# One decoder layer on one core: spectra turned by 90 degrees, channel sums within the vector products, first inverse moved

**Profile.** How to read it: one execution, slowest core, us unless ns; L and a number is a source line. 1 busy time by engine, 2 the same in 40 slices (tenths; PEclk the granted TensorE clock), 3 DMA queues, 4 the chain that set the end, 5 groups by cost and what they waited for, 6 DMA issues and landing times.

```text
span 242.1 us, 3644 instructions
## 1 busy us (share of the span) xinstructions
PE 190.0 (78%) x1109; PEld 99.1 (41%) x1114; DVE 182.7 (75%) x589; ACT 149.7 (62%) x258; POOL 79.6 (33%) x118
## 2 busy tenths in 40 slices
PE   7887799799988999799959979967898541155960
PEld 2343124336543566355526544733443210022960
DVE  5499995888787677968431396976678999788993
ACT  2653636748667566767873110155998997899643
POOL 5002113142155411671286130082001699000184
PEclk9999758999997999999999997999999796559997
DMA  2906412830074000000000001110000000000014
GB/s 75 286 16 140 120 67 81 158 106 2 24 152 112 0 5 0 5 4 2 3 0 0 3 0 36 46 27 3 0 3 0 0 0 0 0 0 0 3 40 134
DMA packets 7381, 10.01 MB, mean 41 GB/s; under 512 B 1034, under 2 KB 5214, under 8 KB 7074
## 3 DMA queue, kind: packets, MB, share of 16 engines
q1 hardware_dynamic: 7105, 9.70, 15.5%
q10 hardware_dynamic: 256, 0.08, 0.1%
HBM read 7.45 MB, written 2.24 MB: 40 GB/s over the span
## 4 chain that ended last, share of the span: by engine, by line
PE 42%; DVE 32%; issue 11%; POOL 6%; ACT 6%; DMA 2%; POOLq 0%; DVEq 0%; ACTq 0%
PE ps L1264 7%; PE ps L1286 6%; DVE masked L827 6%; PE ps L1508 5%; PE ps L1242 3%; POOL rstd L499 3%; DVE amax L1121 3%; DVE stats L844 3%; PE ps L1299 2%; ACT early_w L787 2%; DVE early_x L1148 2%; DVE early_p L1185 2%; PE ps L1310 2%; DVE early_q L1126 2%; PE ps L1353 2%
## 5 line engine op out<-in xcount | busy, mean ns | idle before, releaser
L827 DVE CUSTOM_DVE_ANT_0 masked<-ps,maskf 128x128 bf16<-128x128 f32 (+3 forms) x128 | 57.1, 486 | 16.8 <-PE ps L1286 16.3
L587 ACT ACTIVATE early_p<-ps 128x384 f32<-128x384 f32 (+1 forms) x96 | 47.7, 524 | 23.4 <-PE ps L1242 13.3
L1286 PE MATMUL ps<-kstack,early_q 96*128 96x128 bf16 (+3 forms) x128 | 34.1, 323 | 7.5 <-DVE mpos L827 6.8
L533 POOL TENSOR_SCALAR_AFFINE_SELECT early_p<-early_p 128x512 f32<-128x512 f32 (+1 forms) x24 | 19.0, 794 | 56.2 <-ACT early_p L587 56.2
L1508 PE MATMUL ps<-early_z,wT 128*128 128x512 f32 x48 | 23.1, 637 | 4.0 <-ACT early_p L753 3.1
L1264 PE MATMUL ps<-early_p,vaug 128*32 128x512 f32 (+3 forms) x256 | 23.9, 470 | 2.0 <-POOL early_p L533 2.0
L1221 PE MATMUL ps<-warm 128*128 128x512 bf16 x62 | 18.7, 440 | 6.8 <-ACT early_x L790 5.1
L1242 PE MATMUL ps<-early_q,kstack 99*128 99x512 bf16 (+1 forms) x64 | 22.5, 367 | 0.7 <-ACT early_q L687 0.4
L494 POOL TENSOR_SCALAR veps<-mv 128x4 f32<-128x4 f32 x11 | 4.3, 395 | 53.8 <-DVE mv L847 53.5
L1286 PEld LDWEIGHTS ps<-kstack,early_q 96*128 96x128 bf16 x128 | 11.2, 103 | 24.0 <-DVE mpos L827 18.2
L1508 PEld LDWEIGHTS ps<-early_z,wT 128*128 128x128 f32 x48 | 9.2, 198 | 16.9 <-issue 8.2
(11 more groups left out here) (193 smaller groups left out, 411.9 us busy)
## 6 DMA issues: line engine op xcount, KB each, us to landing
early_q<-q_parts SPq DMA_DIRECT2D x18, 128.0 KB, 4.0
q_parts<-q SPq DMA_DIRECT2D x9, 128.0 KB, 1.7
early_xT<-in_xT_dram SPq DMA_DIRECT2D x4, 256.0 KB, 3.6
out_dram<-early_z SPq DMA_DIRECT2D x3, 256.0 KB, 2.3
wraw<-in_ffn_dram SPq DMA_DIRECT2D x1, 576.0 KB, 3.5
early_x<-in_dft_dram SPq DMA_DIRECT2D x2, 256.0 KB, 4.2
early_x<-in_idft_dram SPq DMA_DIRECT2D x1, 512.0 KB, 3.9
shift<-wrapped_weights SPq DMA_DIRECT2D x1, 480.0 KB, 3.7
```

What stands on the lines that cost most here:

```text
L533: g.affine_select(out=v, in_=v, compare_op=ALU.is_ge, fill=0.0, base=0, pattern=pattern, channel_multiplier=-1).then_inc(probs_ready, 1)
L587: s.activation(probs[:, n % RING, 0:w], ps[:, n % AHEAD, 0:w], ACT.Exp, scale=SCALE).then_inc(exp_done, 1)
L827: ins = v.tensor_tensor_reduce(masked[m % 2][:, j * w:(j + 1) * w], ps[:, 3 + m % 2, j * w:(j + 1) * w], maskf[:, T - w:T], 1.0, LOWEST, A ...
L1286: last = mm(o, qstack[b % 3][0:NS, h0 + h, P * t:P * (t + 1)], kstack[b % 3][0:NS, 0:w], start=True, stop=True)
```

**Timings so far.**

- time, median of 3 runs: 243.81 us (241.6 to 244.0)
- profiled execution, its own time: 243.86 us
- profiled execution, span of the trace: 242.1 us
- mean granted TensorE clock: 0.916
- PE busy: 190.0 us (78%), 1109 matmuls
- DVE busy: 182.7 us (75%), 589 instructions
- ACT busy: 149.7 us (62%)
- POOL busy: 79.6 us (33%)
- chain that ended last: PE 42%, DVE 32%, issue 11%, POOL 6%, ACT 6%, DMA 2%

**Reference program.**

```python
# after x = layernorm(x + attention(x)), per sequence of T = 512 rows
q = (queries @ Wq + bq);  k = (keys @ Wk + bk);  v = (values @ Wv + bv)   # k, v padded to 512 rows
qf, kf = rfft(qt), rfft(kt)
c = qf.real * kf.real + 1j * -(qf.imag * kf.imag)
corr = irfft(c, n=Lq)
mean_value = mean(corr, axis=(1, 2))            # over all channels
weights, delay = top_k(mean_value, 12)
tmp_corr = softmax(weights)
gathered = v at (delay + arange(L)) % L
agg = einsum('bk,bkhdl->bhdl', tmp_corr, gathered)
x = layernorm(x + agg @ Wo + bo)
```

**Change tried.** Forward spectra swap their two operands: the result has frequencies on the partitions and channels along the row, four tiles of 128 by 128. The context's spectra are made in the same layout. DVE's product becomes four reducing products, one for each tile, whose sums over the row are the spectrum's entries; the matmuls against ones (freq_sum) and ACT's copy go away, and the one term that they added for frequency zero is made once, ahead, as a job of its own (ctx_dc), and is the initial value of the first reduction. In the loop POOL's inverse root, add_bo and add_bp take other slots. In the tail the first inverse is split in an odd half, ahead of the last turn, and an even half, ahead of the last projection; the largest delays of group 0 come before the normalisation and part of its weights before the last product. The residual put of the last projection is made within the loop's last units; warm matmuls stand at other points. The diff, cut to its core (functions moved without a change are left out):

```diff
@@ -58,7 +58,6 @@
 
 
 PE_SLOTS = {
-    2: [("freq_sum", -2)],
     4: [("heads_out", -1, 1)],
     7: [("attn_turn", -1)],
     10: [("attn_proj", -1)],
@@ -68,15 +67,15 @@
     17: [("heads_out", 0, 0)],
     22: [("freq", -1)],
 }
-PE_ONCE = {26: [("ctx_kT",)], 28: [("ctx_kq",)], 30: [("ctx_z", 0)], 54: [("ctx_z", 1)], 75: [("ctx_vT",)], 78: [("ctx_z", 2)],
+PE_ONCE = {26: [("ctx_kT",)], 28: [("ctx_kq",)], 30: [("ctx_z", 0)], 35: [("ctx_dc",)], 54: [("ctx_z", 1)], 75: [("ctx_vT",)], 78: [("ctx_z", 2)],
            80: [("ctx_vo",)], 83: [("ctx_z", 3)], 90: [("w_turn", 0)], 92: [("w_turn", 1)], 93: [("w_turn", 2)]}
 FREQ_TILES = {20: [0], 21: [1], 22: [2, 3]}
 NHALF = NT // 2
+PUT_AT = ALL_UNITS - 4
 TH = T // 2
 ROWS_AT = {5: 1} | {SLOTS * k - 9: k for k in range(2, HALVES)}
 
 ACT_SLOTS = {
-    3: [("freq_sum", -2)],
     8: [("attn_turn", -1)],
     9: [("q", 2)],
...
@@ -95,14 +94,14 @@
     13: [("k", 2)],
     15: [("k_last", 2)],
     18: [("heads_out", 0, 0)],
-    23: [("freq", -1)],
+    0: [("freq", -2)],
 }
-DVE_ONCE = {29: [("context_sums",)]} | {n: [("weights", i)] for i, n in enumerate((74, 76, 78, 80, 82, 86, 88))}
+DVE_ONCE = {29: [("context_sums",)], ALL_UNITS - 1: [("freq", B - 2)]} | {n: [("weights", i)] for i, n in enumerate((74, 76, 78, 80, 82, 86, 88))}
 POOL_SLOTS = {
-    11: [("q_third", 2), ("inv_std", -1)],
+    8: [("add_bp", 0)],
+    12: [("q_third", 2), ("inv_std", -1)],
     18: [("fold", -1)],
-    19: [("add_bo", -1)],
-    20: [("add_bp", 0)],
+    20: [("add_bo", -1)],
 }
 
 
@@ -128,8 +127,7 @@
 BESIDE = {(0, 0): ("spread", 6), (0, 1): ("spread", 7), (0, 3): ("q", 1), (0, 6): ("v", 0), (0, 9): ("k", 1),
           (1, 0): ("first_rows",)}
 START_JOBS = FIRST_JOBS + list(BESIDE.values())
-TAIL_JOBS = [("freq_sum", B - 2), ("heads_out", B - 1, 1), ("attn_turn", B - 1), ("attn_proj", B - 1), ("inverse", 0), ("freq", B - 1),
-             ("freq_sum", B - 1), ("inverse", 1)]
+TAIL_JOBS = [("heads_out", B - 1, 1), ("attn_turn", B - 1), ("inverse", 0), ("attn_proj", B - 1), ("freq", B - 1), ("inverse", 1)]
 DELAY_GROUPS = [range(B - 1), range(B - 1, B)]
 MISC = START_JOBS + [j for n in range(ALL_UNITS) for j in pe_jobs(n)] + TAIL_JOBS
 ORDER = {j: n for n, j in enumerate(MISC)}
@@ -151,7 +149,7 @@
             else:
                 banks.append(other)
                 other = other if held else 13 - other
-    return banks + [6, 7, 6, 4, 7, 6, 7, 6]
+    return banks + [7, 6, 5, 4, 6, 6]
 
 
...
@@ -629,9 +628,9 @@
                     if job[1] >= 1:
                         act.wait_ge(misc_filled, ORDER[("attn_proj", job[1] - 1)] + 1)
                     s.activation(attnT[:, :], src, ACT.Copy).then_inc(freed(job), 1)
-                elif kind == "freq_sum":
+                elif kind == "ctx_dc":
                     landed(act, job)
-                    s.activation(spec[:, :, job[1]], src[:, 0:NT], ACT.Copy).then_inc(freed(job), 1)
+                    s.activation(dc[:, :], src[:, 0:B], ACT.Copy).then_inc(freed(job), 1)
                 elif kind == "ctx_vT":
                     landed(act, job)
                     act.wait_ge(s_cw, 48)
...
                 elif kind == "ctx_z":
                     landed(act, job)
-                    s.activation(zT[:, job[1], :], src, ACT.Copy).then_inc(freed(job), 1)
+                    s.activation(zf[:, job[1]].rearrange("p f c -> p (f c)"), src, ACT.Copy).then_inc(freed(job), 1)
                 elif kind == "ctx_vo":
                     landed(act, job)
                     s.activation(vo[:, :, :], src[0:SHIFT_ROWS, :].rearrange("p (b c) -> p b c", b=B), ACT.Copy)\
@@ -724,11 +723,8 @@
                 act.wait_ge(top_made, g + 1)
                 s.activation(ecorr[0:n, :], corr[0:n, :], ACT.Exp, bias=ntop[0:n, 0:1]).then_inc(ecorr_made, 1)
 
-            for job in TAIL_JOBS:
-                if job == ("inverse", 0):
-                    delay_exp(0)
-                else:
-                    side(job)
+            side(TAIL_JOBS[1])
+            delay_exp(0)
             delay_exp(1)
 
...
@@ -898,9 +894,14 @@
                 elif kind == "freq":
                     b = job[1]
                     landed(dve, job)
+                    done(dve, ("ctx_z", b))
+                    done(dve, ("ctx_dc",))
                     if b >= 1:
-                        dve.wait_ge(misc_filled, ORDER[("freq_sum", b - 1)] + 1)
-                    v.tensor_tensor(prod[:, :], src, zT[:, b, :], ALU.mult).then_inc(freed(job), 1)
+                        done(dve, ("freq", b - 1))
+                    for f in range(NT):
+                        ins = v.tensor_tensor_reduce(prod[:, P * f:P * (f + 1)], src[:, P * f:P * (f + 1)], zf[:, b, f, :], 1.0,
+                                                     dc[:, b:b + 1] if f == 0 else 0.0, ALU.mult, ALU.add, accum_out=spec[:, f, b:b + 1])
+                    ins.then_inc(freed(job), 1)
 
             def k_last(b):
 
@@ -979,9 +980,10 @@
             def inverse_sums(g):
 
                 n = len(DELAY_GROUPS[g])
+                src = bank(("inverse", g))
+                dve.wait_ge(odd_filled, g + 1)
+                link(v.tensor_copy(codd[0:n, :], ps[0:n, 3, TH:T]))
                 landed(dve, ("inverse", g))
-                src = bank(("inverse", g))
-                link(v.tensor_copy(codd[0:n, :], src[0:n, TH:T]))
                 if g > 0:
                     dve.wait_ge(ecorr_made, g)
...
@@ -1010,12 +1012,45 @@
                         side(("k", 1))
                     if unit == (1, 5):
                         k_last(1)
-            side(TAIL_JOBS[1])
+            def largest_delays(g):
+
+                n = len(DELAY_GROUPS[g])
...
-            side(TAIL_JOBS[1])
+            side(TAIL_JOBS[0])
+            inverse_sums(0)
-            inverse_sums(0)
+            largest_delays(0)
...
-            largest_delays(0)
+            delay_weights(0)
             side(("freq", B - 1))
-            delay_weights(0)
+            finish_weights(0)
             inverse_sums(1)
             largest_delays(1)
             delay_weights(1)
+            finish_weights(1)
 
 
...
@@ -1292,13 +1300,32 @@
                     waits_for_bank(ORDER[job])
                     pe.wait_ge(s_dft, 16)
                 for t in tiles:
-                    odd, half = divmod(t, NHALF)
-                    if half == 0:
+                    odd = t // NHALF
+                    if t % NHALF == 0:
                         pe.wait_ge(fold_made, 2 * job[1] + odd + 1)
-                    f = slice(odd * TH, (odd + 1) * TH)
-                    last = mm(bank(job)[:, f], fold[:, odd, half, :], dft[:, half, f], start=(half == 0), stop=(half == NHALF - 1))
+                    f = slice(P * t, P * (t + 1))
+                    for half in range(NHALF):
+                        last = mm(bank(job)[:, f], dft[:, half, f], fold[:, odd, half, :], start=(half == 0), stop=(half == NHALF - 1))
                 if t == NT - 1:
                     last.then_inc(misc_filled, 1)
+
+            def inverse_half(job, odd):
+
+                bs = DELAY_GROUPS[job[1]]
+                for half in range(NHALF):
+                    f = NHALF * odd + half
+                    out = ps[:, 3, :] if odd else bank(job)
+                    last = mm(out[0:len(bs), odd * TH:(odd + 1) * TH], spec[:, f, bs[0]:bs[-1] + 1], idft[:, f, :],
+                              start=(half == 0), stop=(half == NHALF - 1))
+                return last
+
+            def inverse_odd(job):
+
+                if job[1] > 0:
+                    done(pe, ("inverse", job[1] - 1))
+                done(pe, ("freq", DELAY_GROUPS[job[1]][-1]))
+                pe.wait_ge(s_idft, 16)
+                inverse_half(job, 1).then_inc(odd_filled, 1)
 
             def side(job):
...
@@ -1351,13 +1378,11 @@
                     done(pe, ("attn_turn", job[1]))
                     for t in range(NT):
                         last = mm(misc[:, P * t:P * (t + 1)], attnT[:, P * t:P * (t + 1)], wp[:, :], start=(job[1] < B - 1), stop=(job[1] < B - 1 or t == NT - 1))
-                elif kind == "freq_sum":
-                    done(pe, ("freq", job[1]))
-                    for f in range(NT):
-                        last = mm(misc[:, f:f + 1], prod[:, P * f:P * (f + 1)], ones[:, 0:1], start=True, stop=(f > 0))
-                        if f == 0:
-                            pe.wait_ge(kf0_made, 1)
-                            last = mm(misc[:, 0:1], kf0[:, job[1], :], bqT[:, :], start=False, stop=True)
+                elif kind == "ctx_dc":
+                    pe.wait_ge(kf0_made, 1)
+                    pe.wait_ge(ctx_made, 1)
+                    for b in range(B):
+                        last = mm(misc[:, b:b + 1], kf0[:, b, :], bqT[:, :], start=True, stop=True)
                 elif kind == "ctx_kT":
                     pe.wait_ge(s_cw, 48)
```

(69 more changed lines are left out.)

**Estimate beforehand.** Bound taken: the tail's chain of waits, crossing engines one at a time. Tail 1.1 + 0.4 + 0.7 + 0.5 - 0.3 = 2.4, loop 0.9 - 0.9, earlier select 0.6: 3.0 us gained, 240.8 us, range 237.6 to 243.6.

**After the run.** Run time went up by 2.1%.

The changed kernel takes 247.7 us (median of 4 runs, 246.3 to 249.2) against 243.5 us, a ratio of 1.0208 with a 95% interval of 1.0157 to 1.0259; measured again on another chip it took 247.4 against 242.7 us. It is slower, and outside the forecast range.

The account below looks back on a forecast made before the run.

Parts of the forecast that it names:

- 0.3 us for each of three batches: Loop, POOL's select ahead of the root: counted as gain, 0.9 us in all, after the root's later end and ACT's longer wait.
- 0.6 us of further benefit: Loop: some further gain from the earlier select on POOL, 0.6 us, added on top of the even loop sum.
- DVE's longer products and PE's split context spectra: Loop: these two were to lose 0.9 us, the same as the select's gain over three batches.
- Sums and copy out, four products in: Tail, product to inverse: 2.4 us dropped, four reducing DVE products of 1.25 us in all put in; 1.1 us gained.
- The copy of the odd half beside the matmuls: Tail, last inverse: the odd half's copy goes beside the even half's matmuls, 0.4 us gained.
- The inverse at full clock: Tail, eight inverse matmuls: more warm matmuls ahead win about half the difference between 3.30 and 1.89 us, 0.7 us.
- First inverse, normalisation, heads: Tail: first inverse, normalisation and heads, moved or freed of waiting, gain 0.5 us.
- The forward spectra: Tail: the forward spectra cost more weight loads, 0.3 us lost.
- The sentence on how it could end slower: Loop: ACT's normalise behind a later root starves exponentials 0.65 us or more per batch, clock falls; about 245.5 us; slower 0.07.

**Why the prediction was wrong.**

**The verdict.** Forecast were 240.8 us and a chance of 0.55 for faster; it was 247.7 against 243.5 us. The tail did what was forecast and a little more, though not by the terms that were forecast. The loop, counted as even or slightly better, took 5.4 us more, and that decides the sign.

**The main cause.** The root moved behind the select in POOL's queue: ACT's normalisation waits for it, PE runs out of work meanwhile, and its clock falls behind the gap. In the profiled execution that made 2.3 of the loop's 5.4 us, and putting it back brought 2.0 to 2.6 us of the median, about half of the loss. The step of the prediction that failed was the one on this order. Two jobs are concerned: the select, the causal mask that PE's value product waits for, and the root, with the shift behind it, that ACT's layer norm waits for. I saw that with the select first the root ends later and ACT waits longer, and still took PE's 1.96 us of waiting for the select as time to be won: 0.3 us for each of three batches, and 0.6 us of further benefit for which I had no row. That wait cost nothing: at that time ACT itself waited for POOL's shift, and PE's next scores waited for ACT. With the select ahead, the shift comes about 0.6 us later in the last batch and ACT waits 2.39 instead of 1.79 us. The value product, now done early, is missing from the gap: PE is busy for 0.68 of 3.00 us, and in the next 3.00 us the mean granted clock is 0.56. Of the three roots in the loop, the second changed nothing by its new place. The first cost time as well: with it moved POOL's addition for the third part of q, beside which a cast of DVE took 1.10 instead of 0.17 us, and ACT's normalisation after the third copy of the heads began 2.60 us after that copy, against 1.75 us with the root put back (2.85 against 2.40 us in the kernel before with and without POOL's new order).

In the kernel before, with no other edit, moving the root (and the third part of q beside it) behind the select took the time from 241.65 to 246.2 us; in the changed kernel, putting it back took it from 247.7 to 245.1 us. Filling the gap with nine warm matmuls, in the kernel before with POOL's new slots, took 246.1 to 244.0 us; this last step is one of medians (12 and 6 runs) and hardly shows in the ratios to the kernel before, 1.0118 and 1.0102. In the profiled executions 0.6 us of the last stretch is the later root itself: ACT's wait for the shift was 2.38 to 2.42 us in all eight with the new order and 1.76 to 1.79 us in all three with the old one; one fall of the clock from 2.4 to 1.2 GHz in that place costs 1.67 us (14.00 against 12.33 us for the same stretch in two executions of the changed kernel). That fall came in five of six executions with the gap, in none of the two with the filler, and in one of three with the old order, so the gap makes it likely and is not its only condition. "TensorE: Matmul & The Clock Gate" in the Trainium skill (Part 1, What's actually happening) says that the clock follows how busy PE has been of late, and that the point of a transition varies with when the kernel's first matmul comes. The runs agree with the first by the counts above, and with the second in that two executions of one changed kernel had the fall at the end of the loop and did not have it.

**What is in the 5.4 us.** 0.2 us came before the first copy of the heads. The stretch with the job for frequency zero took 1.3 us more and the next one 0.2 us less, the three behind them 1.3 us more, nearly all of it where DVE's products now stand. The last stretch took 2.8 us more: 0.6 for the later root, 1.7 for the fall of the clock and 0.5 that stays with the root put back. So 2.3 us hang on POOL's order at the end of the loop, and up to 0.85 us more on it after the third copy.

**Products and context spectra.** I let 0.9 us go for DVE's longer products and PE's split context spectra. The products cost by their place more than by their length: at the head of a batch they stand before the masked maxima, and PE waits 1.34 us for those. The two stretches with products grew by 0.72 and 0.48 us. The four matmuls of 1 column for frequency zero (1.05 us with their passes) were not in my sum at all; they stand straight ahead of k's projection, and the stretch with them grew by 1.31 us. But the next stretch took part of it back. With the root put back and the clock up it was 11.47 us; for the kernel before I estimate 12.2 us there, from 12.64 us with POOL's new order less the 0.45 us of that order, as ACT no longer waits in it for DVE's work on k (0.53 us in the kernel before, nothing with the root put back). The last stretch keeps 0.5 us with the root ahead (11.70 against 11.20 us), where the residual put has been added; with the put back in the tail the loop ended 0.97 us earlier and the rest took 0.93 us more, so the place of the put is worth nothing. With the products back at their old place and the job for frequency zero cut to one matmul (batches 1 to 3 then take batch 0's term), beside the root put back, the kernel took 243.0 us, 2.1 us less than with the root alone. The ratios to the kernel before don't show this difference (0.9997 and 1.0001), and the four stretches where the clock fell in neither execution account for 1.1 us of it.

**The tail, 2.4 us forecast, 2.9 us measured.** Sums and copy out, four products in: 1.1 forecast, 1.3 measured (2.40 to 1.10 us). The copy of the odd half beside the matmuls: 0.4, and 0.4 measured (0.49 us from the inverse's end to the additions, then 0.08). The inverse at full clock: 0.7 forecast as half of the difference, 1.4 measured (3.30 to 1.89 us), mis-sized to the safe side. That is the change and not chance in one trace: the inverse took 1.89 us in all six profiled executions with the new tail, and 2.60 to 3.30 us in four of five with the old one. First inverse, normalisation, heads: 0.5 forecast, nothing measured; from the last copy of the heads to the product it was 12.24 us and is 12.25. The first inverse in the gaps and the early largest delays only changed places with other work: the stretch stays bound by the chain heads, turn, projection, norm, fold, spectrum, and the product now starts 0.35 us after the spectrum's last matmul, behind DVE's own delay weights, instead of 0.09. The forward spectra cost 0.06 us more, not 0.3. In all 3.1 us up to DVE's additions, of which 0.2 us are lost again, as the first delayed product now ends last, behind the shift matrix's DMA.

**The other side.** The sentence on how it could end slower named the right mechanism, a later root that starves the exponentials and a clock that falls in the gaps, with 245.5 us and a chance of 0.07 for slower. It asked for 0.65 us or more in each batch; that was right in size for the last one (0.6 us), the second cost nothing, and the first cost by another way, through DVE. The time was 2.2 us short, and the costs above and falls of the clock elsewhere are in that; the chance was far too low for a mechanism that could be read from the wait of 1.79 us in the same trace as the 1.96 us.

**What stays open.** Even with the filler the kernel before with POOL's new slots stays 2.3 us over its neighbour by the median, and 0.6 us of that is the later root at the end of the loop and 0.45 us the order after the third copy; where the rest lies isn't shown, as the clock's falls in the feed-forward stage also differ between executions. The same holds for the root alone: 4.5 us by the medians are more than these two and the 1.67 us of a fall. The changed kernel with the root back is at 245.1 us by the median, though its profiled execution took only 242.97.

**What to carry to other kernels.**

Before moving a job so that a wait goes away, ask what the waiting engine would wait for next: PE's 1.96 us for the select lay beside ACT's 1.79 us for the same POOL queue, and only the second was on the path, as the moved root showed (ACT waits 0.6 us longer, PE's gain is lost). Order a helper's queue by who is last in the chain, not by who waits longest. And when work moves out of a gap on PE, look at the busy time left in that gap, for the clock can fall behind it: the same kernel then loses more than the gap, and in some executions only, so compare medians of many runs.

A new job of tiny matmuls costs what its weight loads and passes cost (1.05 us for four columns in four matmuls, 0.39 us for four columns in one); place it where PE has slack, and a longer vector job where nobody waits behind it. And before a longer stretch is called a loss, look at the next one, and at the clock in both: here the next one took part of the 1.31 us back.

**What the runs showed of the hardware.**

- Some work took longer on POOL while DVE was busy, and the other way round: POOL's power on 128x4 elements took 2.13 us in the three executions in which DVE multiplied 128x1152 weights beside it, and about 1.05 us in the loops of the others; a copy of 3x4 elements on DVE took 0.73 to 0.75 us while POOL added 128x512 elements, and 0.16 us elsewhere; a cast of 128x16 elements took 1.10 us while POOL added 128x512 elements, and 0.17 us in the kernel before. "GPSIMD Engine Reference" in the Trainium skill (8. Key points) says that GpSimd shares its SBUF interfaces with VectorE and contends with DVE instructions in a 2-port mode or with two SBUF inputs. The trace agrees for the first, whose DVE operation has two inputs from SBUF.
- A reducing product of 128x128 float32 from PSUM took 0.29 us (0.35 us with a start value from SBUF) and its accumulator read 0.08 us; four took 0.99 us from first start to the end, against 0.69 us for one product of 128x512 without sums.
- The eight inverse matmuls for one batch took 1.89 us at a granted clock of 1.0 and 3.30 us where it had fallen; 1.89 us is also what they took for three batches.
- Executions of one kernel on one chip differed by up to 6 us (244.5 to 250.7 us for the kernel with the put in the tail).
